# Routing weight rows: broadcast by DMA through a ring of eight float32 buffers in place of selecting matmuls

## What was changed

VectorE no longer splits the routing rows into three bf16 parts. It evicts them once as float32, and they are stored as float32. In the last stage each row is read by a DMA that repeats it into all 128 partitions (128 x 512 float32, 256 KB), through a ring of eight buffers; the sync engine issues these loads between its y loads. The selecting matmuls, their table and their PSUM operand go.

```diff
@@ -50,7 +50,7 @@
     ybf_s = nc.dram_tensor("ybf_s", [8, 128, NCH, 512], BF16,
                            kind="Internal").ap()
     y32_s = nc.dram_tensor("y32_s", [D, L], F32, kind="Internal").ap()
-    w3_s = nc.dram_tensor("w3_s", [80, L], BF16, kind="Internal").ap()
+    wf_s = nc.dram_tensor("wf_s", [E, L], F32, kind="Internal").ap()
 
     identb_h = nc.inline_tensor(np.eye(128, dtype=ml_dtypes.bfloat16),
                                 "c_identb").ap()
@@ -72,12 +72,6 @@
     cv_h = nc.inline_tensor(
         np.broadcast_to(np.array([1e-5], np.float32), (128, 1)).copy(),
         "c_cv").ap()
-    sel3_np = np.zeros((80, E, 128), dtype=ml_dtypes.bfloat16)
-    for h in range(E):
-        for part in range(3):
-            sel3_np[32 * part + h, h, :] = 1.0
-    sel3_h = nc.inline_tensor(sel3_np.reshape(80, E * 128), "c_sel3").ap()
-
     A = contextlib.ExitStack()
     with A:
         sem = lambda n: A.enter_context(nc.semaphore(n))
@@ -163,9 +157,7 @@
         vb1 = at("vb1", [128, 512])
         rs1 = at("rs1", [128, 512])
         r128 = at("r128", [128, 512])
-        w3r = at("w3r", [80, 512], BF16)
-        wmid = at("wmid", [E, 512], BF16)
-        wres = at("wres", [E, 512])
+        wrow = at("wrow", [E, 512])
         asq1 = at("asq1", [128, 5, 512], BF16)
         assert top[0] <= top_off
 
@@ -194,9 +186,12 @@
         rstd = at("rstd", [128, 512], off=mid_off + 8192)
         aoN = at("aoN", [128, 512])
         invL = at("invL", [128, 512])
+        wb_7 = at("wb_7", [128, 512])
+        assert top[0] <= mid_off + 16384
         a2 = at("a2", [128, 20, 512], off=ar1_off)
         waoT_0 = at("waoT_0", [128, E, 512], BF16)
-        w3 = at("w3", [80, L], BF16)
+        wb_0 = at("wb_0", [128, 4, 512])
+        assert top[0] <= hi_off
         waoT_1 = at("waoT_1", [128, E, 512], BF16, off=hi_off)
         ys = at("ys", [128, 4, 512])
         asq = at("asq", [128, 2, 512], BF16)
@@ -204,7 +199,9 @@
         m2 = at("m2", [128, 512], BF16)
         mx = at("mx", [128, 4, 8])
         negm = at("negm", [128, 4])
-        sel3 = at("sel3", [80, E, 128], BF16)
+        wb_4 = at("wb_4", [128, 3, 512])
+        wb = [wb_0[:, 0, :], wb_0[:, 1, :], wb_0[:, 2, :], wb_0[:, 3, :],
+              wb_4[:, 0, :], wb_4[:, 1, :], wb_4[:, 2, :], wb_7[:]]
         assert top[0] <= top_off
 
 
@@ -796,7 +793,6 @@
         s_yb = [sem(f"yb_loaded{i}") for i in range(3)]
         s_pe = sem("experts_projected")
         NVU = 27
-        WTE = 5
 
 
 
@@ -888,9 +884,9 @@
                 ).then_inc(s_yst[m // 2 % 5], 16)
 
             def store_w(p):
-                e.wait_ge(s_wte, 5 * p + 5)
-                e.dma_start(w3_s[:, p * 512:(p + 1) * 512],
-                            w3r[:]).then_inc(s_wts, 16)
+                e.wait_ge(s_wte, p + 1)
+                e.dma_start(wf_s[:, p * 512:(p + 1) * 512],
+                            wrow[:]).then_inc(s_wts, 16)
 
             e.wait_ge(s_q, 128)
             for n in range(4):
@@ -944,7 +940,7 @@
                          stop=True).then_inc(s_bm, 1)
                 e.wait_ge(s_s2, p + 1)
                 if p > 0:
-                    e.wait_ge(s_wte, WTE * p)
+                    e.wait_ge(s_wte, p)
                 e.matmul(pBS[:], bm[:], s2c[:], start=True,
                          stop=True).then_inc(s_bs, 1)
 
@@ -1200,22 +1196,11 @@
 
 
             def w_rows(p):
-                n = 5 * p
                 e.wait_ge(s_wtp, p + 1)
                 if p > 0:
                     e.wait_ge(s_wts, 16 * p)
-                e.tensor_copy(w3r[0:16, :], pXw[:]).then_inc(s_wte, 1)
-                e.wait_ge(s_wte, n + 1)
-                e.tensor_tensor(wres[:], pXw[:], w3r[0:16, :],
-                                ALU.subtract).then_inc(s_wte, 1)
-                e.wait_ge(s_wte, n + 2)
-                e.tensor_copy(wmid[:], wres[:]).then_inc(s_wte, 1)
-                e.wait_ge(s_wte, n + 3)
-                e.tensor_copy(w3r[32:48, :], wmid[:]).then_inc(s_wte, 1)
-                e.tensor_tensor(w3r[64:80, :], wres[:], wmid[:],
-                                ALU.subtract).then_inc(s_wte, 1)
-
-            e.memset(w3r[:], 0.0)
+                e.tensor_copy(wrow[:], pXw[:]).then_inc(s_wte, 1)
+
             for c in range(8):
                 for k in range(16):
                     n = 16 * c + k
@@ -1312,7 +1297,7 @@
                 e.wait_ge(s_pq, 64)
                 e.wait_ge(s_av, 128)
             elif x == 2:
-                e.wait_ge(s_wte, WTE * 8)
+                e.wait_ge(s_wte, 8)
             elif x == 24:
                 e.wait_ge(s_pqb, 64)
             elif x == first_of[1]:
@@ -1409,8 +1394,7 @@
 
 
         s_m2z = sem("shift_rows_zeroed")
-        s_w3 = sem("w_rows_loaded")
-        s_wb = sem("w_broadcast")
+        s_wb = [sem(f"w_broadcast{i}") for i in range(8)]
         s_yl = [sem(f"y_block_loaded{i}") for i in range(4)]
         s_s1 = sem("scores_for_max")
         s_mx = sem("block_max")
@@ -1467,19 +1451,33 @@
                     y32_s[s * 128:(s + 1) * 128, t * 512:(t + 1) * 512]
                 ).then_inc(s_yl[n % 4], 16)
 
+            def load_w(x):
+                T, ei = x // 16, x % 16
+                if x >= 128:
+                    return
+                if x >= 8:
+                    e.wait_ge(s_wa, x - 7)
+                e.dma_start(
+                    wb[x % 8],
+                    wf_s[ei:ei + 1, T * 512:(T + 1) * 512]
+                    .broadcast_to([128, 512])
+                ).then_inc(s_wb[x % 8], 16)
+
             e.wait_ge(s_wts, 128)
             e.wait_ge(s_pe, len(items))
             e.wait_ge(s_mixs, steps_before[-1])
             e.wait_ge(s_oc, 16)
-            e.dma_start(w3[:], w3_s).then_inc(s_w3, 16)
-            e.dma_start(sel3[:].rearrange("p a b -> p (a b)"),
-                        sel3_h[:]).then_inc(s_w3, 16)
             for n in range(3):
                 load_y(n)
+            for x in range(8):
+                load_w(x)
             for T in range(9):
                 for k in range(SLOTS):
                     if T > 0:
                         load_y(16 * (T - 1) + k + 3)
+                    if k >= 11:
+                        for p in range(WP[k - 11]):
+                            load_w(16 * T + wp0[k - 11] + p + 8)
 
         def po_out(e):
             for c in range(8):
@@ -1499,7 +1497,7 @@
                 prev, n1 = k - 2, 4 * (T + 1)
                 if prev < 0:
                     if T > 0:
-                        e.wait_ge(s_wa, 16 * T + prev + 1)
+                        e.wait_ge(s_exp, c0(T) + prev + 1)
                 elif prev < n1:
                     e.wait_ge(s_mx, c0(T) + prev + 1)
                 else:
@@ -1561,17 +1559,6 @@
                          pt[:, idx % 6, q0:512], start=(kb == 0),
                          stop=last).then_inc(s_pva, 1)
 
-            def w_bcast(T, ei):
-                if ei < 2:
-                    e.wait_ge(s_exp, c0(T + 1) + ei - 1)
-                else:
-                    e.wait_ge(s_wa, 16 * T + ei - 1)
-                if T == 0 and ei == 0:
-                    e.wait_ge(s_w3, 32)
-                e.matmul(pS[:, ei % 2, :], sel3[:, ei, :],
-                         w3[:, T * 512:(T + 1) * 512], start=True,
-                         stop=True).then_inc(s_wb, 1)
-
             def p2_item(T, kb):
                 if kb < 4 * T + 4:
                     st_block(T, kb)
@@ -1595,11 +1582,7 @@
                                if T < 8 and p2_slot(T, kb) == k]
                     if T < 8 and k == 10:
                         k_items += [n1, n1 + 1]
-                    w_items = []
-                    if T < 8 and k >= 11:
-                        w_items = [wp0[k - 11] + p for p in range(WP[k - 11])]
                     at_b, at_k = spread(len(b_items)), spread(len(k_items))
-                    at_w = spread(len(w_items))
                     if T > 0:
                         c = T - 1
                         n = 16 * c + k
@@ -1626,9 +1609,6 @@
                         for kb, pos in zip(k_items, at_k):
                             if pos == ei:
                                 p2_item(T, kb)
-                        for wi, pos in zip(w_items, at_w):
-                            if pos == ei:
-                                w_bcast(T, wi)
                     if T > 0 and n > 0:
                         sumsq(n - 1)
             sumsq(127)
@@ -1667,9 +1647,8 @@
 
             def scale(T, ei):
                 x = 16 * T + ei
-                e.wait_ge(s_wb, x + 1)
-                e.tensor_tensor(waoT(T)[:, ei, :], aoN[:],
-                                pS[:, ei % 2, :],
+                e.wait_ge(s_wb[x % 8], 16 * (x // 8 + 1))
+                e.tensor_tensor(waoT(T)[:, ei, :], aoN[:], wb[x % 8],
                                 ALU.mult).then_inc(s_wa, 1)
 
             def add_res(n):
```

## The program it belongs to

```python
# x: (8, 4096, 2048); one batch element per core
x = layernorm(x + attn(x, wq, wk, wv, wu, wo))     # linear attention, 16 heads
# mixture block, 16 experts, one shared head of width H = 128
logits = l2norm(x, -1) @ l2norm(sim, 0) - sigmoid(gates)
w = probs * (mask > 0)                             # (tokens, 16), float32
q, k, v = mix(q_proj), mix(k_proj), mix(v_proj)    # weighted sums over the experts
ao = softmax(causal(q @ k.T * scale)) @ v          # (tokens, 128)
wa = einsum('ne,nh->enh', w, ao)                   # ao scaled by each expert's weight
x = layernorm(x + einsum('enh,ehc->nc', wa, o_proj))
```

## Where the time went without the edit

| | before |
|---|---|
| time, median of 3 (lowest to highest) | 4480.91 us (4479.23 to 5292.51) |
| profiled execution: time / span | 4481.23 / 4479.7 us |
| granted TensorE clock of the cores | 0.991 to 0.993 |
| busy: TensorE / VectorE / ScalarE | 4357.8 (97%) / 1733.0 (39%) / 787.9 us (18%) |
| DMA mean over the span | 96 GB/s |
| DMA in the first of 40 slices of the page | 246 GB/s |
| chain of waits: TensorE / DMA / VectorE | 93% / 2% / 2% |
| selecting matmuls, line 1571: count, median of one | 128, 381 ns |
| scalings, line 1671: count, median of one | 128, 687 ns |
| TensorE's wait for the last splitting of rows, line 1215 | 3.5 us, once |

### Profiler output for the unedited kernel

One profiled execution on the slowest core, in us unless ns is written; L12 is line 12 of the kernel. 1 busy time (PEld: TensorE's weight loads), 2 busy tenths in 40 slices (PEclk: granted clock), 3 DMA queues, 4 the chain that ended last, 5 costly groups with the idle time before them and its releaser, 6 DMA issues.

```text
span 4479.7 us, 54395 instructions; the slowest of 8 cores (4466.5 to 4479.7 us)
## 1 busy us (share of the span) xinstructions
PE 4357.8 (97%) x20597; PEld 1998.4 (45%) x21014; DVE 1733.0 (39%) x2138; ACT 787.9 (18%) x1289; POOL 134.9 (3%) x205
## 2 busy tenths in 40 slices
PE   6999999999999999999998999999999998999998
PEld 3444444444444444444444444444444443444443
DVE  1100000012222222235565645544445577456544
ACT  2000000024444444412221000000000000222331
POOL 0100000000000000000000000000000000000001
PEclk9999999999999999999999999999999998999999
DMA  9933501152113511176674744241121131233323
GB/s 246 154 73 80 106 35 38 38 101 72 55 57 81 108 57 57 39 184 177 198 217 135 166 113 104 57 90 42 38 66 38 48 116 62 74 110 95 97 90 129
DMA packets 262321, 430.72 MB, mean 96 GB/s; under 512 B 14227, under 2 KB 152852, under 8 KB 254820
## 3 DMA queue, kind: packets, MB, share of 16 engines
q1 hardware_dynamic: 200612, 281.98, 20.9%
q0 software_dynamic: 56976, 124.27, 14.6%
q10 hardware_dynamic: 4480, 20.97, 1.3%
HBM read 383.00 MB, written 118.10 MB: 112 GB/s over the span
## 4 chain that ended last, share of the span: by engine, by line
PE 93%; DMA 2%; DVE 2%; issue 1%; SPq 1%; ACT 0%; POOL 0%; DVEq 0%; ACTq 0%; POOLq 0%
PE pE L1341 29%; PE pQU L658 20%; PE pP L518 19%; PE pO L1614 10%; PE pW L981 7%; DMA xs<-x_fm 1%; PE pS L1515 1%; PE pAO L1560 1%; PE pS L1571 1%; PE pS L1539 1%; PE pS L1542 1%; PE pKV L533 1%; PE pL L1558 1%; PE pN L638 1%; PE pSS L1585 1%
## 5 line engine op out<-in xcount | busy, mean ns | idle before, releaser
L1341 PE MATMUL pE<-arena,ybf 128*128 128x512 bf16 x4013 | 882.1, 379 | 4.4
L1341 PEld LDWEIGHTS pE<-arena,ybf 128*128 128x128 bf16 x4096 | 400.1, 98 | 479.5
L1614 PE MATMUL pO<-waoT,arena 128*128 128x512 bf16 x2001 | 524.2, 380 | 2.6 <-DVE waoT L1671 0.2
L981 PE MATMUL pW<-ou,arena 128*128 128x512 bf16 x1997 | 447.7, 379 | 5.5 <-issue 1.3
L1370 DVE TENSOR_TENSOR wstage<-pE,wrt 128x1024 bf16<-128x1024 f32 x192 | 235.0, 1224 | 546.4 <-PE pE L1341 546.1
L603 DVE CAST vtmr<-pP 128x1024 bf16<-128x1024 f32 x64 | 78.4, 1225 | 781.3 <-PE pP L518 781.3
L1727 ACT ACTIVATE pt<-pS 128x512 bf16<-128x512 f32 (+2 forms) x144 | 80.5, 559 | 1424.9 <-PE pS L1545 1357.8
L1378 DVE TENSOR_REDUCE accf<-wstage 128x128 f32<-128x1024 bf16 x168 | 322.3, 1918 | 18.7 <-DVE wstage L1370 1.8
L981 PEld LDWEIGHTS pW<-ou,arena 128*128 128x128 bf16 x2048 | 197.2, 98 | 264.2 <-issue 35.2
L1614 PEld LDWEIGHTS pO<-waoT,arena 128*128 128x128 bf16 x2048 | 198.5, 98 | 232.0 <-issue 3.5
L518 PE MATMUL pP<-ar0a,xb 128*128 128x512 bf16 x1002 | 230.0, 386 | 12.0 <-ACT ar0a L457 10.7
(11 more groups left out here) (192 smaller groups left out, 3665.3 us busy)
## 6 DMA issues: line engine op xcount, KB each, us to landing
ybf<-ybf_s SPq DMA_DIRECT2D x60, 1024.0 KB, 6.5
xb<-xbf_s SPq DMA_DIRECT2D x24, 2048.0 KB, 10.1
xs<-x_fm SPq DMA_DIRECT2D x128, 256.0 KB, 5.3
ys<-y_s SPq DMA_DIRECT2D x128, 256.0 KB, 2.9
z_fm<-a POOLq DMA_DIRECT2D x64, 512.0 KB, 3.2
y_s<-abuf SPq DMA_DIRECT2D x56, 512.0 KB, 8.5
xbf_s<-xb SPq DMA_DIRECT2D x8, 2048.0 KB, 10.7
oub_s<-oust SPq DMA_DIRECT2D x64, 256.0 KB, 2.0
```

The costliest lines, as they stand in the source:

```text
L981: mm = e.matmul(pW[:, n % 4, :], arena0[:, j, k * 128:(k + 1) * 128], ou[c % 2][:, j, :], start=(j == 0), stop=(j == NCH - 1))
L1341: mm = e.matmul(pPE[x % 3][:, nn * 512:(nn + 1) * 512], ybf[i % 3][:, j, (g % 2) * 128:(g % 2 + 1) * 128], wpart(pi, hf, j, nn), start=(j ...
L1614: mm = e.matmul(pO2[:, n % 2, :], arena0[:, ei, k * 128:(k + 1) * 128], waoT(c)[:, ei, :], start=(ei == 0), stop=(ei == E - 1))
```

## On the chip

The edit cost 1.9% of the run time.

| | before | after |
|---|---|---|
| time, median of all runs (lowest to highest) | 4485.18 us (4477.31 to 5292.51) | 4819.01 us (4559.16 to 5366.74) |
| ratio of undisturbed runs, 95% interval | | 1.0187 [1.0164, 1.0211] |
| profiled execution, span of core 7 | 4470.6 us | 4543.6 us |
| last stage, core 7 (from the first scaling's operand to the end) | 682.9 us | 764.4 us |

The kernel became slower by 1.9%, some 84 us.

A forecast was written before the change was run, and what follows sets the result against it. The prediction took TensorE to bound the kernel where the change acts. Gains of 24 (matmuls), 2 and 3 (tile 0) and 2 (splitting) summed to 31 us; late rows might return a few; likeliest 4451 us, range 4440 to 4472.

The forecast's parts named there:

- the size of the y loads, which land in 2.8 us: Last stage: the 128 added loads of 256 KB were priced like y loads, landing in 2.8 us.
- a few us: Last stage: what some late weight rows might give back of the gain.
- sixteen loads, 4.2 MB in 25 us, on top of 87 GB/s: Five output blocks: added load traffic keeps the DMA engines busy, yet within the 246 GB/s of the first slice.
- The predicted sum: Whole kernel: gains of 24 + 2 + 3 + 2 = 31 us.
- 24 us for 112 matmuls at 0.215 us each: Tiles 1 to 7: removing 112 selecting matmuls from the TensorE stream saves 24 us.
- 2 + 3 us in tile 0: Tile 0: scalings back to back take 10 us instead of 12; an earlier first output block saves 3 more.
- 2 us for the splitting of the rows: Before the last stage: TensorE's 3.5 us wait for the last three-part bf16 splitting goes, counted as 2 us.
- The other side: Last stage: slow loads delay VectorE, stalling TensorE 6 to 8 us per tile, 4500 us; no chance of its own given.
- about 4.5 us ahead of its use at the tightest: Ring loads: a row is requested roughly 4.5 us, about one output block, before use; each tile starts with eight rows.

## Review

### Why the prediction was wrong

The prediction was 4451 us, 0.7% faster than before, in a range of 4440 to 4472; the fastest executions of the changed kernel took 4559 to 4570 us, 1.9% slower. The main cause is the source of the new loads. Each reads one 2 KB row 128 times. Such a load takes a median of 10.5 us to land on core 7 and keeps the core's 16 DMA engines fully busy at 74 GB/s while the neighbouring core does the same, and at 146 GB/s while it does not; loads from 128 different rows ran at 320 GB/s and landed in 5.8 us. With only the source rows replaced by different ones, the kernel took 4448 to 4453 us in its five fastest executions.

**The step that failed.** The prediction said that the added loads are "the size of the y loads, which land in 2.8 us", and priced them by those loads, with "a few us" for late rows. Size and queue were indeed the same; the source addresses were not, and the rows that the prediction went by had no load with a repeated source. Even different rows landed in 5.8 us, twice the 2.8. The DMA engines were to be busy but sufficient: sixteen loads, 4.2 MB in 25 us, on top of 87 GB/s, said to be within the 246 GB/s of the kernel's first slice. Added up, 168 + 87 is 255 GB/s, above that mark. The mark did not decide either, for with different rows the same engines reached 320 GB/s. What decided was that repeated rows came one per 3.65 us in tile 0, sixteen in 58 us instead of 25. The last stage moved only 130 GB/s, yet the DMA engines were busy for 60% of it, because with both neighbours loading each packet from a repeated row held its engine for 0.42 us instead of 0.09. The busy share of the DMA engines, not GB/s, showed this.

**The gain was close.** The predicted sum was 31 us: 24 us for 112 matmuls at 0.215 us each, 2 + 3 us in tile 0 and 2 us for the splitting of the rows. With distinct rows the passes of tiles 1 to 6 are shorter by 3.1 to 3.9 us each, against 16 x 0.215 = 3.4, and the last stage takes 654.9 us instead of 682.9: minus 28.0 on core 7, where the sum had 29 for that stage. The first pass gave 3.2 us on core 7 (0.5 to 4.0 over the cores) of the 5 counted for tile 0, and the stretch after the last scaling's operand gave 3.5. The wait for the last splitting of rows fell from 3.5 to 1.1 us, against the 2 counted; in the time at which the cores reach the last stage, which varies by 13 us from core to core, it can't be seen. The run with only eight loads lies near: 0.9954 [0.9930, 0.9978], where 31 us would be 0.9931.

**The other side was named, its size was not.** The prediction gave, as the strongest way to be slower, loads that slow each other, VectorE held on a late row and TensorE stalled behind it for 6 to 8 us per tile, 4500 us. That is what happened, though behind late maxima (35.2 us) and late scaled operands (32.0 us) more than behind the residual add (25.4 us, through the squares that ScalarE forms of its result). Against the run with distinct rows it was 23 us in the first pass (84.7 for 61.9) and 5 to 16 us in each of the next six (77.0 for 71.6, up to 110.8 for 95.1), 97 us together. The prediction had a row requested about 4.5 us ahead of its use at the tightest. The ring covers more: loads that landed in 5.8 us made VectorE wait 1.6 us in all. Landings of 10.5 us were beyond it, and sixteen loads at one per 3.65 us would last 58 us of a pass that took 65 to 98 us before, so they met the y loads of the same queue too.

**What late rows cost TensorE.** In the last stage it did the same 2988 recorded matmuls as with distinct rows in 109.5 us more: 83 us more idle (764.4 - 654.2 against 654.9 - 627.7) and 26.5 us more busy. The three waits just named make up the idle time: 92.6 us together, against 9.4 with distinct rows. The granted clock was 0.92 in the mean instead of 0.98; between 3786 and 3800 us, where each matmul waited for a row, it was at 0.50, the lower level of 1.2 GHz, and a single matmul took 0.58 us instead of 0.38. Over the last stage TensorE was busy for 59 us at that level, against 10 with distinct rows. Half of the 49 us between them is 25 us, which accounts for nearly all of the 26.5: about a quarter of the loss is work done at the lower clock after stalls.

**The queue.** With all slow loads kept but no scaling waiting for them the kernel still took 4529 us, 1.2% more than before: VectorE then waited 83.8 us on core 7 for the y loads that the sync engine issues between them. So slow loads cost time wherever they are first waited for. The Trainium skill, DMA: Bandwidth & Descriptors, section "Issuing engines are not separate DMA queues", says that transfers started by the scalar, sync or gpsimd engine all run on the same 16 DMA engines and interleave. By that rule a second issuing queue would spare the y loads the waiting in line but not the busy engines. No run here shows it.

The same page of the Trainium skill, section "Latency and other measured facts", reports that copies whose partitions' rows lie 4 MiB apart fall to about half their rate, and infers, unverified, that they meet in the same memory channels. No run here has rows so far apart; rows 16 KB apart and rows side by side landed nearly alike (5.8 and 5.1 us on core 7), so this distance does not explain the loss.

**What stays open.** Why a repeated row is slow inside the memory is not shown; the runs show only that it is, and that it slows further when the neighbouring core does the same. With each row stored 16 times and each copy read 8 times running, the loads landed in 8.7 us and the kernel took 4496 us; with 8 copies read in turn it took 4573 us, as slow as with one. Number and order of the copies changed together there, and no run read one row of another tensor again and again.

### What to carry to other kernels

Price a load by its source addresses too: a DMA that repeats one row into all partitions can be limited by that row, and neither its size nor its packet count tells. Compare busy share with bytes moved before trusting a bandwidth budget; engines at 100% and 74 GB/s gave it away here. Add up all the rates of a stretch before comparing the sum with a rate seen elsewhere, and ask what the neighbouring core reads at the same time. Where an engine off the critical path works in order, a wait of its own can be paid by TensorE twice: here in 83 us of idle time and then in some 25 us of work at the lower clock.

### What the runs showed that was not expected

- A load of 128 packets of 2 KB from one memory row took 3.65 us of all DMA engines of the core, 0.42 us per packet, while the neighbouring core loaded too; from 128 different rows a packet took 0.09 us.
- The neighbouring core halves the rate of repeated rows: 146 GB/s with it quiet, 74 with it loading its own. Two neighbours loading different rows at once got 287 and 247 GB/s.
- The number of different rows per load against its median landing on core 7: 1 row 10.5 us (10.5 to 13.7 over cores 4 to 7), 8 rows 12.6 us (9.7 to 12.6 over the eight cores), 16 rows 8.7 us, 128 rows 5.1 and 5.8 us.
- A VectorE multiply with both operands in SBUF took as long as with one in PSUM: 690 ns after, 687 before.
